# Two attention stages: value tiles moved to the query bank, VectorE's token work moved within two steps

### Which function is being tuned?

```python
def _L0_attn_ref(inputs, conv_w, conv_b, wq, bq, wk, bk, wv, bv, wo, bo, proj_w, proj_b):
    x = lax.conv_general_dilated(inputs, conv_w, window_strides=(1,), padding='SAME', ...) + conv_b
    q, k, v = jnp.split(x, 3, axis=-1)              # each 128 wide, then in blocks of 128 tokens
    qh = jnp.einsum('btd,dhe->bthe', q, wq) + bq    # 16 heads of 64; kh and vh in the same way
    scores = jnp.einsum('bqhe,bkhe->bhqk', qh * scale, kh)
    p = jax.nn.softmax(jnp.where(causal, scores, NEG_INF), axis=-1)
    o = jnp.einsum('bhqk,bkhe->bqhe', p, vh)
    o = jnp.einsum('bqhe,hed->bqd', o, wo) + bo
    return o.reshape(N, L, W_) @ proj_w + proj_b

def _L1_attn_ref(x, Wq, bq, Wk, bk, Wv, bv, Wo, bo):
    q = (x @ Wq.T + bq).reshape(b, l, h, hd).transpose(0, 2, 1, 3)   # 32 heads of 16; k and v in the same way
    scores = jnp.einsum('bhqd,bhkd->bhqk', q, k) / math.sqrt(hd)
    attn = jax.nn.softmax(jnp.where(causal, scores, -jnp.inf), axis=-1)
    out = jnp.einsum('bhqk,bhkd->bhqd', attn, v)
    return out.transpose(0, 2, 1, 3).reshape(b, l, d) @ Wo.T + bo

x = x + 0.5 * ffn0(layernorm(x))
x = x + _L0_attn_ref(layernorm(x), ...)
x = x + 0.5 * ffn0(layernorm(x))
x = x + 0.5 * ffn1(layernorm(x))
x = x + _L1_attn_ref(layernorm(x), ...)
x = x + 0.5 * ffn1(layernorm(x))
```

### What does the change do?

In the block attention the value tiles leave bank 7 for bank 5, the bank of queries and keys. There is one of them in each of the four steps: the second half of the heads (h = 1) in steps 0 and 1, the first half of the next sequence in steps 2 and 3. The first queries and keys of most steps wait for the eviction of the value tile of the step before, in place of the eviction of the queries and keys before them. Bank 7 keeps the transposes, the convolutions and the output tiles. In step 0 the first convolution stands ahead of the weighted values, and the second convolution ahead of the product that joins the heads; the third convolution, in step 1, also stands ahead of that product now. ScalarE's and VectorE's lists follow. In the second attention VectorE's list changes in two steps: in step 3 its copy of transposed probabilities comes ahead of the two normalised token tiles of the next sequence, and in step 4 the low part of the second token tile is made directly behind that copy, ahead of masking, maxima and reciprocals. No instruction is added or taken out.

```diff
--- before.py
+++ after.py
@@ -557,8 +557,8 @@
             after_project(i - 3, 0)
         elif t == 0 and exists(i - 1):
             after_conv(i - 1, 2)
-        elif t and exists(i - 1):
-            after_values(i - 1, 0, 0)
+        elif t and exists(i - 3):
+            after_project(i - 3, 1)
         elif t:
             after_tokens(i, 0)
         for k in range(KD):
@@ -568,10 +568,6 @@
     def convolve(i, n):
         if n == 0:
             after_tokens(i, 1)
-            if exists(i - 1):
-                after_values(i - 1, 1, 0)
-        elif n == 1 and exists(i - 1):
-            after_values(i - 1, 1, 1)
         else:
             after_conv(i, n - 1)
         product(ps[:, 7, 0:SEQ],
@@ -582,8 +578,11 @@
     def queries_keys(i, r):
         if r == 0:
             after_conv(i, 1)
-        if at_least(PAIRS * i + r, 1):
-            pe.wait_ge(s.qk_out, PAIRS * i + r)
+        if r % 2 or r < PAIRS // 2 and not exists(i - 1):
+            if at_least(PAIRS * i + r, 1):
+                pe.wait_ge(s.qk_out, PAIRS * i + r)
+        else:
+            pe.wait_ge(s.v_out, 2 * BLK * i + r // 2 - 1)
         for n, at in enumerate((WQ_AT, WK_AT)):
             last = product(ps[:, 5, n * SEQ:(n + 1) * SEQ], [(cols(at + r * P, P), lambda part: M.cv[part][:, n, :])])
         last.then_inc(s.qk_done, 1)
@@ -591,21 +590,11 @@
     def values(i, h, b):
         if h == 0 and b == 0:
             after_conv(i, 2)
-        if h == 0 and b == 0 and exists(i - 2):
-            after_project(i - 2, 1)
-        elif h == 0 and b == 0 and exists(i + 1):
-            after_tokens(i + 1, 0)
-        elif h == 0 and b == 1 and exists(i + 1):
-            after_tokens(i + 1, 1)
-        elif h == 0 and b == 1:
-            after_values(i, 0, 0)
-        elif h == 1 and b == 0:
-            after_values(i, 0, 1)
-        elif h == 1 and exists(i + 1):
-            after_conv(i + 1, 0)
+        if h == 0 or b == 0 or exists(i + 1):
+            pe.wait_ge(s.qk_out, PAIRS * i + 2 * (2 + 2 * h + b))
         else:
             after_values(i, 1, 0)
-        product(ps[:, 7, :], [(lambda part: M.cv[part][:, 2, b * P:(b + 1) * P], cols(WV_AT + h * D, D))])\
+        product(ps[:, 5, :], [(lambda part: M.cv[part][:, 2, b * P:(b + 1) * P], cols(WV_AT + h * D, D))])\
             .then_inc(s.v_done, 1)
 
     def scores(i, c):
@@ -669,8 +658,6 @@
             pe.wait_ge(s.att_lo, i + 1)
             if exists(i + 2):
                 after_conv(i + 2, 2)
-            elif exists(i + 1):
-                after_values(i + 1, 1, 1)
             else:
                 after_project(i - 1, 1)
         product(ps[:, 7, :], [(lambda part: M.att[part][:, t * P:(t + 1) * P], cols(PROJ_AT, D))])\
@@ -693,28 +680,21 @@
             tokens(i + 2, 0)
         if c == 3 and exists(i + 2):
             tokens(i + 2, 1)
-        n, u = unit_of(i, c - 1)
-        if exists(n):
-            weigh(n, u)
-        if c == 0 and exists(i):
-            values(i, 1, 0)
         if c == 0 and exists(i + 1):
             convolve(i + 1, 0)
+        n, u = unit_of(i, c - 1)
+        if exists(n):
+            weigh(n, u)
+        n = i + c // 2
+        if exists(n):
+            values(n, int(c < 2), c % 2)
+        if c < 2 and exists(i + 1):
+            convolve(i + 1, c + 1)
         if c == 2 and exists(i - 1):
             project(i - 1, 1)
         n, u = unit_of(i, c - 2)
         if exists(n):
             join(n, u)
-        if c == 0 and exists(i):
-            values(i, 1, 1)
-        if c == 0 and exists(i + 1):
-            convolve(i + 1, 1)
-        if c == 1 and exists(i + 1):
-            convolve(i + 1, 2)
-        if c == 2 and exists(i + 1):
-            values(i + 1, 0, 0)
-        if c == 3 and exists(i + 1):
-            values(i + 1, 0, 1)
 
     pe.wait_ge(s.w_split, W0_COLS // D)
     pe.wait_ge(s.zeros, 4)
@@ -742,7 +722,7 @@
 
     def values(i, h, b):
         act.wait_ge(s.v_done, 2 * BLK * i + 2 * h + b + 1)
-        act.activation(M.v[:, b, h * D:(h + 1) * D], ps[:, 7, :], ACT.Copy).then_inc(s.v_out, 1)
+        act.activation(M.v[:, b, h * D:(h + 1) * D], ps[:, 5, :], ACT.Copy).then_inc(s.v_out, 1)
 
     def exponentials(i, c):
         act.wait_ge(s.shifted, C_UNITS * i + c + 1)
@@ -777,26 +757,19 @@
             tokens(i + 2, 0)
         if c == 3 and exists(i + 2):
             tokens(i + 2, 1)
-        n, u = unit_of(i, c - 1)
-        if exists(n):
-            outputs(n, u)
-        if c == 0 and exists(i):
-            values(i, 1, 0)
         if c == 0 and exists(i + 1):
             convolved(i + 1, 0)
-        if c == 0 and exists(i):
-            values(i, 1, 1)
-        if c == 0 and exists(i + 1):
-            convolved(i + 1, 1)
+        n, u = unit_of(i, c - 1)
+        if exists(n):
+            outputs(n, u)
+        n = i + c // 2
+        if exists(n):
+            values(n, int(c < 2), c % 2)
+        if c < 2 and exists(i + 1):
+            convolved(i + 1, c + 1)
         if c == 1 and exists(i - 1):
             act.wait_ge(s.wo_done, i)
             biased(M.att[0][:, :], ps[:, 6, 0:SEQ], BO_AT).then_inc(s.att_hi, 1)
-        if c == 1 and exists(i + 1):
-            convolved(i + 1, 2)
-        if c == 2 and exists(i + 1):
-            values(i + 1, 0, 0)
-        if c == 3 and exists(i + 1):
-            values(i + 1, 0, 1)
 
     act.wait_ge(s.b_in, 32)
     act.wait_ge(s.zeros, 4)
@@ -899,20 +872,18 @@
             token_rests(i + 2, 1)
         if exists(n):
             maxima(n, u)
-        n, u = unit_of(i, c - 1)
-        if exists(n):
-            out_rests(n, u)
         if c == 0 and exists(i + 1):
             convolved(i + 1, 0)
+        n, u = unit_of(i, c - 1)
+        if exists(n):
+            out_rests(n, u)
+        if c < 2 and exists(i + 1):
+            convolved(i + 1, c + 1)
         if c == 2 and exists(i - 1):
             residual(i - 1, 1)
-        if c == 0 and exists(i + 1):
-            convolved(i + 1, 1)
         if c == 1 and exists(i - 1):
             dve.wait_ge(s.att_hi, i)
             biased_rest(M.att[1][:, :], ps[:, 6, 0:SEQ], M.att[0][:, :], BO_AT).then_inc(s.att_lo, 1)
-        if c == 1 and exists(i + 1):
-            convolved(i + 1, 2)
 
     dve.wait_ge(s.zeros, 4)
     dve.wait_ge(s.b_in, 32)
@@ -1364,11 +1335,13 @@
             dve.tensor_tensor(lo, M.stage[u % STAGES1], f32(hi), ALU.subtract).then_inc(s.w_split, 1)
 
     def step(i, u):
+        if exists(i):
+            turned(i, u)
         if u == 3 and exists(i + 1):
             normalise(i + 1, 0)
             normalise(i + 1, 1)
-        if exists(i):
-            turned(i, u)
+        if u == 4 and exists(i + 1):
+            token_rests(i + 1, 1)
         n, w = unit1_of(i, u + 3)
         if exists(n):
             masked(n, w)
@@ -1376,8 +1349,6 @@
         n, w = unit1_of(i, u + 2)
         if exists(n):
             reciprocals(n, w)
-        if u == 4 and exists(i + 1):
-            token_rests(i + 1, 1)
         n, w = unit1_of(i, u - 2)
         if w % 2 == 0 and exists(n):
             out_rests(n, w // 2)
```

More of the change, by code:

```diff
@@ L695, in step @@
             tokens(i + 2, 1)
+        if c == 0 and exists(i + 1):
+            convolve(i + 1, 0)
         n, u = unit_of(i, c - 1)
@@ L698, in step @@
             weigh(n, u)
-        if c == 0 and exists(i):
-            values(i, 1, 0)
-        if c == 0 and exists(i + 1):
-            convolve(i + 1, 0)
+        n = i + c // 2
[3 more added lines that the diff above has]
+            convolve(i + 1, c + 1)
         if c == 2 and exists(i - 1):
@@ L779, in step @@
             tokens(i + 2, 1)
+        if c == 0 and exists(i + 1):
+            convolved(i + 1, 0)
         n, u = unit_of(i, c - 1)
@@ L782, in step @@
             outputs(n, u)
-        if c == 0 and exists(i):
-            values(i, 1, 0)
-        if c == 0 and exists(i + 1):
-            convolved(i + 1, 0)
-        if c == 0 and exists(i):
-            values(i, 1, 1)
-        if c == 0 and exists(i + 1):
-            convolved(i + 1, 1)
+        n = i + c // 2
[3 more added lines that the diff above has]
+            convolved(i + 1, c + 1)
         if c == 1 and exists(i - 1):
```

### What did one profiled run look like?

How to read it: one execution, slowest core, us unless ns; L and a number is a source line. 1 busy time by engine, 2 the same in 40 slices (tenths; PEclk the granted TensorE clock), 3 DMA queues, 4 the chain that set the end, 5 groups by cost and what they waited for, 6 DMA issues and landing times.

```text
span 2547.0 us, 35142 instructions
## 1 busy us (share of the span) xinstructions
PE 2320.9 (91%) x13942; PEld 1916.8 (75%) x13942; DVE 1077.0 (42%) x1555; ACT 755.4 (30%) x1628; POOL 729.9 (29%) x636
## 2 busy tenths in 40 slices
PE   6999998788888779999999999878888887999999
PEld 5888886677777668888888888656777775788887
DVE  2323315345554533233332322377777776222221
ACT  1212110234443312121111111165566664111111
POOL 6400005133333373000720000045555554710000
PEclk9999995799999889999999999989899999899999
DMA  5100007200000031000300000100000000310000
GB/s 157 51 0 0 0 1 269 83 1 1 0 0 0 1 104 43 0 0 4 96 27 0 0 0 0 46 26 2 1 0 0 0 0 9 108 34 0 16 17 17
DMA packets 40319, 70.85 MB, mean 28 GB/s; under 512 B 5777, under 2 KB 7569, under 8 KB 40241
## 3 DMA queue, kind: packets, MB, share of 16 engines
q1 hardware_dynamic: 29216, 49.70, 6.7%
q10 hardware_dynamic: 11024, 20.06, 2.2%
HBM read 57.09 MB, written 12.65 MB: 27 GB/s over the span
## 4 chain that ended last, share of the span: by engine, by line
PE 84%; DVE 9%; ACT 3%; issue 2%; POOL 1%; DMA 1%; SPq 0%; DVEq 0%; ACTq 0%; POOLq 0%
PE ps L204 38%; PE ps L215 19%; PE ps L536 8%; PE ps L1087 4%; PE ps L1130 3%; PE ps L1115 2%; PE ps L1101 2%; PE ps L1160 2%; PE ps L1482 1%; PE ps L1146 1%; PE ps L191 1%; DVE sb_a_p L1323 1%; DVE sb_a_sums L858 1%; DVE sb_a_neg_max L1330 1%; ACT sb_a_k L727 1%
## 5 line engine op out<-in xcount | busy, mean ns | idle before, releaser
L204 PE MATMUL ps<-sb_ffn_xT_hi,sb_ffn_gate_hi 128*128 128x512 f32 (+1 forms) x704 | 277.3, 394 | 7.1 <-DVE sb_ffn_xT_lo L306 7.1
L204 PE MATMUL ps<-sb_ffn_xT_hi,sb_ffn_gate_lo 128*128 128x512 f32 (+1 forms) x704 | 276.4, 393 | 0.0
L204 PE MATMUL ps<-sb_ffn_xT_lo,sb_ffn_gate_hi 128*128 128x512 f32 (+1 forms) x704 | 276.4, 393 | 0.0
L215 PE MATMUL ps<-sb_ffn_down_hi,sb_ffn_hT_hi 128*128 128x512 f32 (+1 forms) x704 | 276.2, 392 | 0.0
L204 PE MATMUL ps<-sb_ffn_xT_lo,sb_ffn_up_hi 128*128 128x512 f32 (+1 forms) x704 | 274.4, 390 | 0.0
L204 PE MATMUL ps<-sb_ffn_xT_hi,sb_ffn_up_hi 128*128 128x512 f32 (+1 forms) x704 | 274.2, 390 | 0.0
L204 PE MATMUL ps<-sb_ffn_xT_hi,sb_ffn_up_lo 128*128 128x512 f32 (+1 forms) x704 | 274.2, 390 | 0.0
L215 PE MATMUL ps<-sb_ffn_down_hi,sb_ffn_hT_lo 128*128 128x512 f32 (+1 forms) x704 | 274.1, 389 | 0.0
L215 PE MATMUL ps<-sb_ffn_down_lo,sb_ffn_hT_hi 128*128 128x512 f32 (+1 forms) x704 | 274.1, 389 | 0.0
L264 ACT ACTIVATE sb_ffn_hT_hi<-sb_ffn_act 128x512 fp32r<-128x512 f32 (+1 forms) x176 | 111.2, 632 | 516.7 <-DVE sb_ffn_act L317 516.7
L317 DVE SCALAR_TENSOR_TENSOR sb_ffn_act<-ps,sb_ffn_act 128x512 f32<-128x512 f32 (+1 forms) x88 | 60.8, 691 | 451.2 <-PE ps L204 451.2
(11 more groups left out here) (174 smaller groups left out, 4717.6 us busy)
## 6 DMA issues: line engine op xcount, KB each, us to landing
sb_ffn_stage<-in_L_gate SPq DMA_DIRECT2D x20, 256.0 KB, 2.7
sb_ffn_stage<-in_L_up SPq DMA_DIRECT2D x20, 256.0 KB, 2.7
sb_ffn_stage<-in_L_down SPq DMA_DIRECT2D x20, 256.0 KB, 2.6
sb_ffn_stage<-merged_gate SPq DMA_DIRECT2D x20, 256.0 KB, 2.7
sb_ffn_stage<-merged_up SPq DMA_DIRECT2D x20, 256.0 KB, 2.7
sb_ffn_stage<-merged_down SPq DMA_DIRECT2D x20, 256.0 KB, 2.6
sb_a_p<-in_a_w SPq DMA_DIRECT2D x18, 256.0 KB, 5.7
out<-sb_x SPq DMA_DIRECT2D x4, 1024.0 KB, 4.2
```

The source lines that it names most:

```text
L204: last = pe.matmul(ps[0:width(m), 2 * (m % 2) + i, :], w[a][:, c:c + width(m)], M.xT[b][:, k, :], start=(k == 0 and q == 0), stop=(k == KD ...
L215: last = pe.matmul(ps[:, 4 + t, :], M.hT[a][0:width(m), m % HR, t * P:(t + 1) * P], M.down[b][0:width(m), m, :], start=(m == 0 and q == 0) ...
```

### How long did it take before?

| What | Value |
|---|---|
| Time, median of 3 runs | 2547.18 us (2545.63 to 2548.23) |
| Profiled execution, its own time | 2550.15 us |
| Its span in the profile | 2547.0 us |
| TensorE matmuls busy | 2320.9 us (91%) |
| VectorE busy | 1077.0 us (42%) |
| ScalarE busy | 755.4 us (30%) |
| GpSimd busy | 729.9 us (29%) |
| Chain that ended last | PE 84%, DVE 9%, ACT 3%, issue 2%, POOL 1%, DMA 1% |
| Mean granted TensorE clock | 0.951 |

### What did the forecast say?

TensorE was taken to bound the kernel where the change acts, so only its stops could shrink: 39 us in the block attention plus 22 and 7 us in the second, 68 us, giving 2479 us, range 2456 to 2504.

### What happened to the run time?

The kernel now needs 3.4% less time.

| | Before | After |
|---|---|---|
| Time, median | 2547.70 us (2545.63 to 2552.68, 4 runs) | 2462.74 us (2459.92 to 2463.86, 4 runs) |
| Span of the profiled execution | 2547.0 us | 2460.8 us |
| PE busy | 2320.9 us (91%) | 2296.5 us (93%) |
| VectorE busy | 1077.0 us | 1076.8 us |
| ScalarE busy | 755.4 us | 755.8 us |

The ratio is 0.9661, with a 95% interval of 0.9645 to 0.9676: 85 us faster. VectorE and ScalarE do the same work in both.

What follows compares the result with a forecast made beforehand.

Steps and rivals of the forecast that it cites:

- The block attention's stops: Block attention, TensorE: 28 us less waiting over five sequences after giving back 2 us, 5.6 us each, 39 us over seven.
- The waits for value evictions: Block attention: with value tiles out of bank 7, convolutions no longer wait for a value eviction; 7.0 us goes.
- The waits for the convolutions' low parts: Block attention: 7.7 us falls behind weighted values, a value tile or the joining product, nearly all of it.
- The waits for token low parts: Block attention: of 15.0 us, the half before a value tile goes, that before the second output tile shrinks; 9 us taken.
- The 6.4 us of waits for the residual: Block attention: a value tile out of bank 7 no longer waits for the residual; 6.4 us goes, listed over about five sequences.
- The softmax loop: Block attention: softmax through ScalarE, VectorE and GpSimd nearly fills short steps; 2 us given back, shared bank 5 included.
- The second attention's wait: Second attention, first queries and keys: 3.1 us a sequence waiting for the second token low part goes, 22 us over seven.
- The clock in the second attention: First queries and keys, 5.50 us behind waits, 2.87 elsewhere: one stop of two gone, 1 us a sequence, 7 us.
- The strongest rival of the forecast: Bank 5 value tiles delay queries and keys 1.5 us at 32 steps, second attention's gain lost: about 2555 us; slower 0.03.

### Why was the prediction right in direction and range, and 16 us short?

The measured outcome is 85 us faster (2547.70 to 2462.74 us, ratio 0.9661), where 68 us were forecast. The main cause is that TensorE no longer stops for readers of a shared PSUM bank and for one late token tile: by the traces, 86 us apart, its idle time fell by 62 us, 41 us in and just ahead of the block attention and 21 us in the second attention. The other 24 us are the same 13942 matmuls running shorter once the stops are gone, 10 us in the block attention and 14 us in the second, most of the latter by a higher clock. The forecast had the idle time nearly right, and was short in the second kind of gain: nothing for it in the block attention and 7 us in the second.

1. **The block attention's stops: right in sum, with luck in its parts.** The forecast said that taking the value tiles out of bank 7, and the new order, would save 39 us of waiting. TensorE's idle time in the stage fell from 59.2 to 21.1 us, 38 us, and by 2.6 us more just ahead of it. A sequence in the middle of the loop had seven stops of 7.1 us in sum and has two of 1.4 us: 5.7 us less, where 5.6 us were forecast. The waits for value evictions (9.9 us over the stage) are gone, and those for the residual came down from 7.3 to 0.9 us. Two parts were off in opposite directions. The waits for the convolutions' low parts were said to go nearly altogether, and went from 1.5 to 0.5 us a sequence (11.3 to 4.1 us over the stage). The waits for token low parts were said to fall by 9 us over five sequences, and fell by 2.5 us a sequence, 12 us: the one of 1.57 us in front of a value tile is gone, and the one in front of the second output tile fell from 1.8 to 0.9 us, as the value tile ahead of it covers the difference. The 6.4 us of waits for the residual were read as five sequences' worth, but 4.0 us of them stand once, in the stage's last stretch (835 to 889 us), and not in every sequence. With the new bank but the convolutions in their old places the kernel was 43 us faster, with both 52 us, so the bank is the larger part and the order of the convolutions worth 9 us.

2. **The softmax loop does not take it back: right.** The forecast gave back 2 us over five sequences for short steps, where the softmax work of the other engines might hold TensorE up. In the five middle sequences after the change no such wait is left; over the whole stage TensorE's waits for GpSimd's probabilities rose from 5.9 to 7.5 us, at its opening and its end. In a sequence at full clock PE is now busy 41.43 of 43.05 us, where it had been 42.16 of 49.50 us with the same 368 matmuls:

```profile
633.20:682.70 49.50, 42.16 (x368) 36.63 (x367) 26.25 (x38) 21.21 (x42) 17.67 (x11) 1.00 0.00 0
```

```profile
617.00:660.05 43.05, 41.43 (x368) 36.67 (x367) 26.32 (x39) 21.38 (x42) 17.68 (x10) 1.00 0.00 0
```

   The first fence is before, the second after; the granted clock is 1.00 in both.

3. **What a stop costs beside its idle time in the block attention: left out of the sum.** This is 10 us that the forecast put at nothing: the stage's busy time fell by 13.1 us, of which 2.7 us are work that is now done ahead of it. Five sequences in the middle of the stage, with 1826 matmuls before and after, show most of it:

```profile
536.85:785.62 248.77, 214.25 (x1826) 187.22 (x1825) 129.40 (x189) 106.12 (x211) 88.50 (x51) 0.97 0.00 1
```

```profile
533.54:746.51 212.97, 205.73 (x1826) 182.50 (x1825) 129.81 (x190) 106.97 (x211) 88.39 (x50) 1.00 0.00 1
```

   Of 35.8 us saved, 27.3 us are idle time and 8.5 us busy time. In the pair of single sequences above 5.7 us are idle time and 0.7 us are busy time of the same matmuls at the same clock. A matmul that starts behind a stop takes longer than its followers; three matmuls of 512 columns behind the 1.57 us stop of the kernel before:

```profile
702.48 0.50 PE L536 MATMUL ps<-sb_a_w_hi,sb_a_cv_hi 128*128 128x512 f32 x1 [1.57 <-DVE sb_a_xT_lo L832]
702.82 0.39 PE L536 MATMUL ps<-sb_a_w_lo,sb_a_cv_hi 128*128 128x512 f32 x1
703.05 0.40 PE L536 MATMUL ps<-sb_a_w_hi,sb_a_cv_lo 128*128 128x512 f32 x1
```

   The starts are 0.34 us apart behind the first and 0.23 us behind the second: about 0.1 us for each stop. The Trainium skill, "TensorE: Matmul & The Clock Gate", "Step-by-step: what each phase is for", says that the drain of one matmul overlaps the fill of the next and that an isolated one can't hide it; the trace agrees in kind. With five stops fewer in a sequence that gives 0.5 of the 0.7 us; over five sequences 0.7 us are 3.6 us. Another 3.5 us fit the clock: matmuls that nobody reads, put into three of the stops of the kernel before, raised the granted clock of its middle sequences from 0.93 to 1.00 of full speed where it had been lowest, and saved 3.5 us over five sequences (2.7 us in the whole program). The last 1.4 of the 8.5 us are not explained, and the split is worked out and not measured by one run. Nearly all that is left of the 10 us lies in the stage's last stretch, where PE was busy 39.7 us at a granted clock of 0.91 and is now busy 37.8 us at 0.96.

4. **The second attention's wait: right.** The forecast was 22 us from the token low part made ahead of masking, maxima and reciprocals. The wait in front of the first queries and keys fell from 23.6 to 1.5 us, 22 us, and the wait in front of the transposes stayed (19.0 and 19.3 us). With 1 us more in other waits the stage's idle time fell by 21 us. With this one move alone the kernel was 31 us faster (2516.04 us), and its second attention took 464.0 us against 463.3 us with the move in step 3 as well.

5. **The clock in the second attention: right in kind, half its size.** The forecast allowed 1 us a sequence, 7 us, since one stop of two stays. The stage gained 35 us, and 14 us of it is busy time of the same matmuls. The first queries and keys took 4.54 to 5.50 us in the seven sequences of the loop before, 35.8 us in sum, and take 2.89 us now, 20.2 us in sum: 15.6 us for that product. About 1.5 us are lost again to transposes that are now slower in most sequences (0.83 to 1.09 us, where five of seven had 0.63 to 0.72 us), and as much to the scores behind them (1.60 us, where they had 0.94 to 1.67 us); the 2 us that are then missing from the 14 were not traced to a product. That the clock, and not the order of work, does this was tried by itself: with matmuls that nobody reads in both stops, and every semaphore wait left as it was, the product took 3.15 us and the kernel was 18 us faster (2528.94 against 2547.08 us). The wrong step was to take half: the stop that stays still brings the clock down (granted 0.62 from 1774.1 to 1778.6 us, after), but the work behind it is now unbroken and the clock is back at 1.00 of its full 2.4 GHz when the product begins, so the product's loss went entirely. Before, the second stop stood right in front of the product. In the four sequences where the product took 5.50 us the clock was at 0.50 (1.2 GHz) all through it, and in the other three (4.54 to 4.65 us) it came back to 2.4 GHz only on the way (granted 0.64 from 1782.7 to 1787.4 us). The Trainium skill, "TensorE: Matmul & The Clock Gate", "What's actually happening", puts it as "the default state is throttled, and activity releases the throttle"; the trace agrees, with extra matmuls as the activity.

The strongest rival of the forecast, that queries and keys would wait in bank 5 as bank 7's users had, did not happen in the loop: in the five middle sequences TensorE never waits for a value tile's eviction from bank 5. Two such waits, 0.7 and 1.9 us, stand at the opening, at 496 and 503 us; the second takes up part of the place where the kernel before stopped for 4.8 us.

### What carries over to other kernels?

Where several products share one PSUM bank, count TensorE's waits for that bank's readers over a whole sequence; here four tiles a sequence, moved to a bank whose users are spread over the steps, removed most of them, at no cost in work. Give an engine's list the order in which the bounding engine needs the results: one small tile made ahead of 4 us of other VectorE work was worth 31 us. Price a stop at more than its idle time: in this kernel about 0.1 us for the restart and, in the second attention, where two stops of over 2 us followed each other, matmuls at half the clock behind them.

### What did the runs show of the hardware that was not expected?

- Extra matmuls made the program faster. With 154 more matmuls of 512 columns (in each of seven sequences nine filled most of the first stop and thirteen, 3.24 us long, the second) the time fell by 18 us.
- One stop of 2.5 us (2.8 us in the first sequence) behind steady work (4.19 of 4.2 us busy at full clock ahead of it in one sequence) was enough to bring the clock down in each of the seven sequences after the change (granted 0.60 to 0.63 behind it, scores 1.60 us in place of 0.9 us), while in the block attention stops of 0.4 to 1.8 us, seven to a sequence, left the clock at 1.00 in whole sequences (633.2 to 682.7 us) and brought it to 0.93 in another (734 to 786 us).
- VectorE's two normalised token tiles took 0.99 us at the opening of the second attention, 2.64 to 2.67 us in its loop before the change (3.33 us in the first sequence), and 2.04 to 2.06 us behind the moved copy (2.73 us in the first). GpSimd was at work on probabilities beside them in the loop; the cause was not tried.
